# A graph network on one core: the root product of a layer, its x and its bias move from the layer's first stage to its last, through a table of transposed activations

### What does this kernel compute?

```python
def _sage_conv(x, src, dst, Wl, Wr, b):
    n = x.shape[0]
    msg_sum = jax.ops.segment_sum(x[src], dst, num_segments=n)
    deg = jax.ops.segment_sum(jnp.ones_like(dst, dtype=x.dtype), dst, num_segments=n)
    agg = msg_sum / jnp.maximum(deg, 1.0)[:, None]
    return agg @ Wl + x @ Wr + b
h = _sage_conv(x, src, dst, W1l, W1r, b1)                                 # 128 -> 256
h = (h - bn_mean) * jax.lax.rsqrt(bn_var + BN_EPS) * bn_gamma + bn_beta
h = jax.nn.relu(h)
out = _sage_conv(h, src, dst, W2l, W2r, b2)                               # 256 -> 128
...
h = jnp.maximum(_layernorm(x, axis=-1), 0.0)
x = x + _L2_gnn_ref(h, edge_index, ...)     # the layer above
h = jnp.maximum(_layernorm(x, axis=-1), 0.0)
x = x + _L3_gnn_ref(h, ...)
```

### Which lines change?

Norm no longer multiplies by W2r. Its product `po` has 128 columns instead of 256 to a tile, in two PSUM banks of which groups take turns; ACT copies it to `mix`, and the two DVE additions of x and b2, the load of x2 and the store of part are gone. Instead it stores fT, the transposed hidden features (512 KB a group), and keeps four slots of it. Close loads x2 and fT. PE sums in one PSUM bank a group: the identity times x (512 columns), a row of ones times b2 (512 columns, one partition), and the eight products of fT with W2r, ahead of the group's gather products; DVE adds that bank to ag in place of part.

```diff
@@ -1212,6 +1212,8 @@
+            dve.memset(c["ones"][:, :], 1.0)
+            dve.tensor_copy(c["b2s4"][:, :, :], over_q(c["b2"], 1))
...
+def hidden(table, g):
+
+
+    first = g.n * -2 * P + (NG - 1) * 2 * P
+    return table[bass.ds(first, 2 * P), :].rearrange("(k p) j -> p k j", p=P)
...
-        x = ph.sb("x", [P, 8, Q, D])
-        fT = ph.sb("fT", [P, 2, 2, Q * P])
+        fT = ph.sb("fT", [P, 4, 2, Q * P])
-        po = ph.ps("po", (P, 2 * GROUP))
+        po = [ph.ps(f"po{k}") for k in range(2)]
-        x_loaded = Stream(ph, "x_loaded", 8)
-        part_stored = Stream(ph, "part_stored", 8)
+        ft_stored = ph.sems("ft_stored", 4)
...
                 if g := t.at(0):
                     ahead(sp, ht_done, g, 4)
                     h_loaded.load(sp, h, s["h2"], g)
-                    part_stored.drained(sp, g)
-                    x_loaded.load(sp, x, s["x2"], g)
                 if g := t.at(6):
                     done(sp, mix_done, g)
                     mix_stored.store(sp, s["mix"], mix, g)
-                    done(sp, part_done, g)
-                    part_stored.store(sp, s["part"], x, g)
+                if g := t.at(3):
+                    sp.wait_ge(f_done, g.n * 2 + 2)
+                    sp.dma_start(hidden(s["ft"], g), fT[:, g.slot(4)]).then_inc(ft_stored[g.slot(4)], 16)
             laps(sp, body, DEPTH, 8)
             mix_stored.end(sp)
-            part_stored.end(sp)
+            for k in range(4):
+                sp.wait_ge(ft_stored[k], 16 * len(range(k, NG, 4)))
...
-                if g := t.at(4):
-                    k = g.slot(8)
-                    x_loaded.landed(dve, g)
-                    dve.tensor_tensor(x[:, k], x[:, k], over_q(c["b2"], P), ALU.add)
-                    dve.drain()
-                    done(dve, prod_done, g)
-                    dve.tensor_tensor(x[:, k], q4(po[:, :], 2 * D)[:, :, D:2 * D], x[:, k],
-                                      ALU.add).then_inc(part_done, 1)
             laps(dve, body, DEPTH, 8)
...
                 if g := t.at(4):
-                    done(act, part_done, g)
+                    done(act, prod_done, g)
                     mix_stored.drained(act, g)
-                    act.activation(mix[:, g.slot(4)], q4(po[:, :], 2 * D)[:, :, 0:D], ACT.Copy).then_inc(mix_done, 1)
+                    act.activation(mix[:, g.slot(4)], q4(po[g.slot(2)][:, :]), ACT.Copy).then_inc(mix_done, 1)
...
                     for k in range(2):
                         act.wait_ge(pre_done, g.n * 2 + (k + 1))
                         if k == 0:
-                            ahead(act, prod_done, g, 2)
-                        act.activation(fT[:, g.slot(2), k], pf[:, :], ACT.Relu,
+                            ahead(act, prod_done, g, 4)
+                            g.emptied(act, ft_stored)
+                        act.activation(fT[:, g.slot(4), k], pf[:, :], ACT.Relu,
                                        bias=c["bns"][:, 2 + k:3 + k], scale=c["bns"][:, k:k + 1]).then_inc(f_done, 1)
...
                 if g := t.at(3):
                     te.wait_ge(f_done, g.n * 2 + 2)
-                    ahead(te, mix_done, g, 1)
-                    ahead(te, part_done, g, 1)
+                    ahead(te, mix_done, g, 2)
                     for q in range(Q):
                         for k in range(2):
-                            last = te.matmul(po[:, q * 2 * D:(q + 1) * 2 * D], fT[:, g.slot(2), k, q * P:(q + 1) * P],
-                                             c["W2"][:, k, :], start=k == 0, stop=k == 1)
+                            last = te.matmul(po[g.slot(2)][:, q * P:(q + 1) * P], fT[:, g.slot(4), k, q * P:(q + 1) * P],
+                                             c["W2"][:, k, 0:D], start=k == 0, stop=k == 1)
                     last.then_inc(prod_done, 1)
...
+        fT = ph.sb("fT", [P, 4, 2, Q * P])
+        pr = [ph.ps(f"pr{k}") for k in range(2)]
         loaded = Stream(ph, "loaded", 4)
+        ft_loaded = ph.sems("ft_loaded", 4)
+        prod_done = ph.sem("prod_done")
...
                 if g := t.at(0):
-                    ahead(sp, x_done, g, 4)
-                    loaded.load(sp, x, s["part"], g)
+                    ahead(sp, prod_done, g, 4)
+                    loaded.load(sp, x, s["x2"], g)
+                    sp.dma_start(fT[:, g.slot(4)], hidden(s["ft"], g)).then_inc(ft_loaded[g.slot(4)], 16)
                 for g in t.four(1, 2):
                     sp.wait_ge(nb_done, g.turn(4) + 1)
                     xo_stored.store(sp, s["state0"], xo, g, XW)
...
                 if g := t.at(1):
                     k = g.slot(8)
-                    loaded.landed(dve, g)
                     done(dve, m.agg_moved, g)
+                    done(dve, prod_done, g)
                     xo_stored.drained(dve, g)
-                    dve.tensor_tensor(xo[:, k, :, 0:D], ag[:, g.slot(2)], x[:, g.slot(4)], ALU.add).then_inc(x_done, 1)
+                    dve.tensor_tensor(xo[:, k, :, 0:D], q4(pr[g.slot(2)][:, :]), ag[:, g.slot(2)], ALU.add).then_inc(x_done, 1)
                     dve.drain()
                     row_statistics(dve, xo, k, sums, mv).then_inc(stat_done, 1)
...
             def body(t):
                 if g := t.at(0):
+                    loaded.landed(te, g)
+                    g.filled(te, ft_loaded)
+                    ahead(te, x_done, g, 2)
+                    out = pr[g.slot(2)]
+                    te.matmul(out[:, :], c["ident"][:, :], x[:, g.slot(4)].rearrange("p q w -> p (q w)"),
+                              start=True, stop=False, skip_group_check=True)
+                    te.matmul(out[:, :], c["ones"][:, :], c["b2s4"][:, :, :].rearrange("p q w -> p (q w)"),
+                              start=False, stop=False, skip_group_check=True)
+                    for q in range(Q):
+                        for k in range(2):
+                            last = te.matmul(out[:, q * P:(q + 1) * P], fT[:, g.slot(4), k, q * P:(q + 1) * P],
+                                             c["W2"][:, k, D:2 * D], start=False, stop=q == Q - 1 and k == 1,
+                                             skip_group_check=True)
+                    last.then_inc(prod_done, 1)
                     m.tensor_block(te, until, g)
             laps(te, body, DEPTH, 11)
...
+        c["b2s4"] = ph.sb("b2s4", [1, Q, D])
+        c["ones"] = ph.sb("ones", [1, P])
```

More of the change, by code:

```diff
@@ L2080, in sage_layer @@
         pf = ph.ps("pf")
-        po = ph.ps("po", (P, 2 * GROUP))
+        po = [ph.ps(f"po{k}") for k in range(2)]
         h_loaded = Stream(ph, "h_loaded", 4)
-        x_loaded = Stream(ph, "x_loaded", 8)
         mix_stored = Stream(ph, "mix_stored", 4)
-        part_stored = Stream(ph, "part_stored", 8)
-        names = ("ht", "hT", "agt", "agT", "pre", "f", "prod", "mix", "part")
-        ht_done, hT_done, agt_done, agT_done, pre_done, f_done, prod_done, mix_done, part_done = (
+        ft_stored = ph.sems("ft_stored", 4)
+        names = ("ht", "hT", "agt", "agT", "pre", "f", "prod", "mix")
+        ht_done, hT_done, agt_done, agT_done, pre_done, f_done, prod_done, mix_done = (
             ph.sem(n + "_done") for n in names)
@@ L2117, in _ @@
         def _(dve):
-            dve.memset(h[:, 0, 2:4, :], 0.0)
-            dve.memset(x[:, 0, 2:4, :], 0.0).then_inc(blanked, 1)
+            dve.memset(h[:, 0, 2:4, :], 0.0).then_inc(blanked, 1)
             until = m.vector_start(dve)
@@ L2350, in build @@
     for name, rows, w in (("node0", N, 2 * D), ("nodeq", N, D), ("sums", N, AW), ("state0", N, XW),
-                          ("xb", N, D), ("h1", N, D), ("r1", N, D), ("h2", N, D), ("x2", N, D), ("mix", N, D), ("part", N, D),
+                          ("xb", N, D), ("h1", N, D), ("r1", N, D), ("h2", N, D), ("x2", N, D), ("mix", N, D), ("ft", NG * 2 * P, GROUP),
                           ("dtab", ET, P), ("wtab", ET, P)):
```

### What did one profiled run look like?

The page is one execution under the profiler, slowest core; times in us unless marked ns, Lnnn a source line. Parts: engine busy times, 40 slices in busy tenths (PEclk is TensorE's granted clock), DMA queues, the critical chain, the costliest instruction groups (busy, mean ns, idle before and its releaser), DMA issues. The chain is left out here.

```text
span 5822.2 us, 104333 instructions
## 1 busy us (share of the span) xinstructions
PE 4313.4 (74%) x20702; PEld 3010.4 (52%) x20703; DVE 3463.0 (59%) x11450; ACT 2396.1 (41%) x5908; POOL 3487.5 (60%) x3294
## 2 busy tenths in 40 slices
PE   1999477677676744667679999996566588888887
PEld 1888344344334433556657777764445445444444
DVE  3998156666665547777733333334666477767776
ACT  0999235444444433444333333331221134343443
POOL 2777587446577845444752223453656677777776
PEclk9999688878887757777889999998666799998998
DMA  4998346445555534555554444443666334444444
GB/s 77 315 330 316 112 96 146 120 108 121 123 121 123 116 66 139 152 142 144 143 142 124 124 124 126 130 120 86 133 129 131 88 97 130 117 121 115 114 113 105
DMA packets 949403, 783.00 MB, mean 134 GB/s; under 512 B 86768, under 2 KB 805645, under 8 KB 948974
## 3 DMA queue, kind: packets, MB, share of 16 engines
q1 hardware_dynamic: 795038, 568.31, 33.7%
q0 software_dynamic: 139104, 197.12, 15.7%
q10 hardware_dynamic: 14832, 13.51, 1.2%
HBM read 430.30 MB, written 359.82 MB: 136 GB/s over the span
## 5 line engine op out<-in xcount | busy, mean ns | idle before, releaser
L875 PE MATMUL relate_pm<-relate_mk,const_Wrel 128*128 128x512 f32 x1616 | 758.0, 624 | 83.3 <-DVE relate_mk L781 83.3
L1400 POOL DMA_INDIRECT norm_ring<-t_h,const_gidx x391 | 387.1, 990 | 632.7 <-PE norm_sums L1471 473.9
L1562 POOL DMA_INDIRECT attend_ring<-t_nodeq,const_qidx x392 | 629.2, 1605 | 119.5 <-issue 118.2
L1400 POOL DMA_INDIRECT weigh_ring<-t_h,const_gidx x391 | 384.5, 983 | 406.8 <-PE weigh_sums L1471 192.8
L1546 POOL DMA_INDIRECT attend_ring<-t_node,const_gidx x392 | 395.3, 1008 | 379.5 <-PE attend_sums L1663 232.1
L1400 POOL DMA_INDIRECT close_ring<-t_mix,const_gidx x391 | 398.4, 1019 | 283.7 <-issue 100.1
L738 POOL DMA_INDIRECT relate_got<-t_state,relate_gi x416 | 477.4, 1148 | 146.1 <-issue 124.7
L875 PEld LDWEIGHTS relate_pm<-relate_mk,const_Wrel 128*128 128x128 f32 x1616 | 316.8, 202 | 455.4 <-issue 305.0
L781 DVE SCALAR_TENSOR_TENSOR relate_mk<-relate_marks,relate_ehT 128x512 f32<-128x512 uint8 x808 | 500.8, 687 | 60.2 <-ACT relate_ehT L838 42.7
L750 POOL DMA_INDIRECT t_sums<-relate_row,relate_si x392 | 439.9, 1122 | 123.8 <-issue 118.0
L1471 PE MATMUL close_sums<-close_ring,close_pick 128*128 x1568 | 314.0, 382 | 137.3 <-DVE close_pick L1431 100.1
(11 more groups left out here) (297 smaller groups left out, 10320.4 us busy)
## 6 DMA issues: line engine op xcount, KB each, us to landing
t_node<-enter_hp SPq DMA_DIRECT2D x97, 512.0 KB
t_state<-close_xo SPq DMA_DIRECT2D x97, 260.0 KB
relate_x<-t_state SPq DMA_DIRECT2D x97, 260.0 KB
t_sums<-const_zeros SPq DMA_DIRECT2D x97, 258.0 KB
relate_ag<-t_sums SPq DMA_DIRECT2D x97, 258.0 KB
enter_x<-in_x_dram SPq DMA_DIRECT2D x97, 256.0 KB
t_xb<-enter_xb SPq DMA_DIRECT2D x97, 256.0 KB, 3.4
t_nodeq<-enter_hq SPq DMA_DIRECT2D x97, 256.0 KB
```

Source lines behind the costliest of these rows:

```text
L875: te.matmul(self.pm[g.half % len(self.pm)][:, :], self.c["Wrel"][:, r, :], self.mk[:, r % self.MK], start=r == 0, stop=r == self.R - 1).th ...
L1400: pl.indirect_dma_start(out=self.ring[:, (t % RING) * D:(t % RING + 1) * D], out_offset=None, in_=self.table[:, :], in_offset=bass.Indirec ...
L1562: pl.indirect_dma_start(out=self.ring[:, (t % RING) * 2 * D + D:(t % RING + 1) * 2 * D], out_offset=None, in_=self.side_table[:, :], in_of ...
```

### How long did it take before?

| | before |
|---|---|
| median of 3 runs | 5838.25 us (5834.2 to 5840.11) |
| the profiled execution's own time | 5824.2 us |
| its span | 5822.2 us |
| PE busy, share of the span | 4313.4 us, 74% |
| DVE, ACT, POOL busy | 3463.0, 2396.1, 3487.5 us |
| mean granted clock of PE | 0.85 |
| phase norm, phase close (from the span's start) | about 2952 to 4006 us, about 4006 to 4640 us |

### What was predicted before the run?

The prediction took norm as bound by PE and close as becoming PE-bound: -164 us in norm and +35 us in close, rounded to -125, gave about 5713 us, range 5665 to 5790.

### Did it help?

The edit cost 3.4% of the run time.

| | before | changed |
|---|---|---|
| median | 5839.2 us (4 runs, 5834.2 to 5841.9) | 6033.3 us (4 runs, 6032.3 to 6039.6) |
| ratio | 1 | 1.0336 (95% interval 1.0318 to 1.0354): slower |
| span of the profiled execution | 5822.2 us | 6031.6 us |
| norm, from its first clear to close's first clear | 1054.4 us | 899.3 us |
| close, from its first clear to relate's first load of x | 731.6 us | 1055.2 us |

The span grew by 209.4 us: norm gave 155 us, near the 164 us forecast; close took 324 us more; relate, whose code did not change, took 27 us more; and norm began 13.5 us later, which is scatter: its beginning lies anywhere between 2951 and 2971 us in the kernels profiled here, and latest in one whose phases up to norm are those of the kernel before. (The row of close in the table holds 94 to 98 us at the start of relate, so close by itself went from 634 to about 958 us.)

What follows compares the result with a forecast made beforehand.

Steps and rivals of the forecast that it cites:

- Norm is bound by PE, and half the columns of the W2 product save 1.67 us a group, 164 us: Norm: PE busy 1004 of 1054 us; W2 product falls from 3.62 to 1.95 us a group, 164 us over 98 groups.
- The two DVE additions that went: Norm: the two DVE additions removed were not in the way; no saving was counted for them.
- Close becomes PE-bound at 6.5 us a group: Close: PE-bound at about 6.5 us a group plus some 30 us of start and end: 670 us, 35 more.
- what close loads more as bytes, in the range: Close: 512 KB a group more raise a DMA share of 0.57; counted only in the range, 5665 to 5790 us.
- The clock rises to where it stands in norm: Close: with PE nearly always busy, its clock rises from 0.66 to where it stands in norm, 0.99.
- The rival that the prediction named: Close: clock stays near 0.66, 9.4 us a group, about 290 us more, total about 5960 us; slower given 0.06.
- PE's work is 6.2 us a group, and the issue gaps hide behind the new matmuls: Close: new matmuls 3.8 us, gather products 1.95, clear 0.38: 6.2 us a group at full clock; issue gaps hidden.
- the 670 forecast: Close: its whole forecast length, 670 us, 35 us more than before, at about 6.5 us a group.
- Nothing else moves: Outside norm and close: the sum has terms only for these two, -164 and +35 us, none for relate.

### Why was the prediction wrong?

The prediction was 5713 us, 125 us faster; the kernel took 6033 us, 194 us slower. The main cause is close: it went from 634 to 958 us. With the stores of xo moved two laps later in SP's order, and nothing else, the changed kernel took 5866 us, so that 169 us of the 324 lost in close come from loads held behind stores. The other 154 us remain with no load held. They come in the main from PE's added work, 4.0 us of matmuls a group: PE is then busy for 533 of 600 us in the middle of close, and leaving out one of these matmuls, of 1.05 us a group, gives 85 us back. That the rest of the 154 us is PE's work too is argued from the lap below, not measured: no kernel was run with the stores later and all the new matmuls left out.

- *Norm is bound by PE, and half the columns of the W2 product save 1.67 us a group, 164 us.* Right, with 155 us measured. The product went from 3.62 to 1.95 us, norm from 1054.4 to 899.3 us; with norm changed alone, and close as before, the whole kernel took 5683 us, 156 us less. The two DVE additions that went were indeed not in the way.

- *Close becomes PE-bound at 6.5 us a group.* This is the step that failed: the sum had no term for a wait of PE for its loads. The prediction counted what close loads more as bytes, in the range, and did not ask when a load is issued. SP takes its instructions in order. Every fourth lap it waits for the row scales of four groups, for the stores, and only behind those stores come the loads of the next four groups. In the kernel before, that wait already stood in SP's waits with 297.8 of 500 us. It was harmless, as DVE took x a lap later than PE takes it now: DVE waited 3.8 us in 500 for it, and moving the stores there left the time at 0.9993. In the changed kernel PE needs x and fT at the start of the lap, in front of the products from which the scales will follow; so the wait for the scales, the stores, the burst and PE's laps became one loop. Four laps took 36.9 us, against 28.2 us for four undisturbed ones: a halt of 4.6 us, and then 7.7 us at a granted clock of 0.50. It isn't the bytes in the first place: without the load of fT, with the order kept, the kernel still took 5973 us, and with the order mended the same bytes came at 169 instead of 136 GB/s.

- *The clock rises to where it stands in norm.* In part. It rose from 0.66 to 0.84 and no further, as matmuls at half clock followed each of 15 halts of 4.0 to 7.1 us; with the stores later it was 0.93, and with the two matmuls of 512 columns last among the new ones as well 0.99. The halt of 4.6 us cost 8.7 us, about twice its length. The Trainium skill, page "TensorE: Matmul & The Clock Gate", section "HAM oscillation — how this bites in real kernels", describes that case, a kernel whose waits for DMA between runs of matmuls put the array back to its slow clock each time; the trace here agrees. The rival that the prediction named, a clock that stays at 0.66 and 5960 us, came near in time but not in its mechanism: the clock wasn't low throughout.

- *PE's work is 6.2 us a group, and the issue gaps hide behind the new matmuls.* Mis-sized, and the gaps did not hide. At full clock the undisturbed lap is 7.05 us: 1.05 each for the two matmuls of 512 columns (0.9 assumed), 1.9 for the eight products, 1.95 for the gather products, a gap of 0.75 that stayed, and 0.3 for the clear. With no load held and without the b2 matmul the undisturbed lap fell to 5.68 us and the time from 5866 to 5778 us, which shows PE's work as the bound of such laps. It isn't the only one: in that kernel PE also stood still for some 3 us about every fourth lap, put down to issue and not to a load, and the mean lap was 7.2 us; the cause is open. Even with SP's order mended, close took some 790 us, against the 670 forecast: half a microsecond a group for the work, and about as much again (the mean lap is 7.6 us), most of it for a clock of 0.93. That gives back all of norm's gain: with the stores later the changed kernel stands at 1.0054 of the one before.

- *Nothing else moves.* Relate, unchanged, takes about 27 us more, 1112.3 us from its first load of x instead of 1084.9. With close as before and the new tables and constants it took 1088.4 us, and in every kernel with all or some of the new matmuls in close 1109 to 1114 us. So it comes with the code or the buffers of close; by which way is open.

What also stays open: why the gap between gather products and clear hides in norm (0.08 us between them) and not in close, since putting the long matmuls right ahead of the gather products, as norm has them, left it at 0.80 us; and why the clock of close was 0.99 in that order and 0.93 in the other.

### What carries over to other kernels?

Before work moves to an engine that takes its data earlier, read the waits of the queue that issues the loads: a store's wait ahead of a load was free here as long as the load's reader came a lap later, and cost 169 us when the reader came first and what it produced was what the store waited for. That wait stands in the profile before the change. Here it was enough to issue the stores two laps later. And price work moved from a PE-bound stage to one with idle PE by the whole lap there, gaps included: 155 us were gained in norm, and close was still 154 us longer with no load held.

### What did the runs show of the hardware?

- After a halt of 4.6 us TensorE's granted clock was 0.50 (1.2 GHz) for 7.7 us of unbroken matmuls, and 1.0 behind them. It also fell without a long halt: with the stores later, in a stretch of close in which PE was busy all the time, the window read 0.54, after laps with gaps of 0.75 to 0.99 us ahead of their clears.

```profile
4325.70:4328.00 2.30, 2.30 (x6) 0.71 (x6) 1.41 (x4) 1.14 (x4) 2.00 (x2) 1.00 0.51 140
4328.00:4331.00 3.00, 3.00 (x16) 3.00 (x17) 1.87 (x9) 0.00 (x0) 2.04 (x3) 0.54 1.19 211
```

- A float32 matmul of 512 columns with one partition of weights takes PE as long as one with 128. In the changed kernel, at a clock of 1.00, the ones times b2 hold it for 1.05 us, from 4337.74 to 4338.79 us, and the identity times x for 1.06 us, from 4336.68 to 4337.74 us, start to start.
